# Preparing the feed-forward's rows inside the second attention

## The chip, the cores and the metric

The kernel runs on one core of a Trainium2 chip. The core has a matrix engine (PE, TensorE, with its weight loads shown apart as PEld), a vector engine (DVE, VectorE), an activation engine (ACT, ScalarE), a general engine (POOL, GpSimd) and a queue engine (SP, SyncE) that issues transfers. Each engine runs its own list of instructions in order; engines wait for one another on semaphores. The metric is the time of one execution in microseconds (us), the median of several runs.

## What is computed

Sixteen batches of 128 rows by 256 columns pass two layers. Layer 0 is a cross-attention and a mixture of experts. Layer 1 is an attention over three streams of context with relative positions, and a feed-forward with rounded weights and activations. Each stage adds its result to its input. The change touches the last two stages. Before its first product the feed-forward normalises each row and rounds it:

```python
def _layernorm(x, axis=-1, eps=1e-05):
    m = jnp.mean(x, axis=axis, keepdims=True)
    v = jnp.var(x, axis=axis, keepdims=True)
    return (x - m) / jnp.sqrt(v + eps)

def act_quant(x):
    scale = 127.0 / jnp.clip(jnp.max(jnp.abs(x), axis=-1, keepdims=True), 1e-05)
    return jnp.clip(jnp.round(x * scale), -128, 127) / scale
```

Then come a product to 1024 columns, a convolution of three taps along the rows, silu, a second rounding, and a product back to 256 columns. The kernel keeps the rounded rows as whole numbers in bf16, which holds them exactly, and one unit (peak / 127) per row, which is multiplied in later.

## The kernel before

The stages follow one another, with a barrier between the second attention (`attention1`) and the feed-forward (`feed_forward`). In both, every engine has a function `steps(b, ...)` that holds its part of one step of a pipeline over the batches, called for each b: the first and last steps written out, those in the middle in a loop on the chip over pairs of batches (p is 0 for an even b and 1 for an odd one). The order of the calls inside `steps` is the order of the engine's work. `there(b)` leaves out what lies outside the 16 batches.

**The second attention, step b.** PE does scores(b) in two halves, between them the transposes of the probabilities of batch b-1, then their weighted sums (`attend`, L1730), in odd steps the text keys of the next pair of batches (`projected`, L1681), then `bands(b-1)` (L1642), `rows(b+2)`, `output(b-1)` (L1744, L1747), `queries(b+2)` (L1692) and `distances` (L1704). VectorE does `rows(b+2)`, which adds the experts' output to x2 in two passes (L1830, L1832) and takes its statistics, then `ends(b-1)` (L1890), `less_max` of both halves (L1863 to L1871) with `rows_normal(b+2)` between them, `shares` of both halves (L1880 to L1884), and `output(b-1)` (L1897), which writes x3, the feed-forward's input. POOL does `inverse_std(b+2)`, two gathers, `normalise` of both halves (L1456: the probabilities times the shares), `tails` (L1463) and `residual(b+1)` (L1450: x2 plus a bias to x2b). ACT empties PSUM for PE and does the exponentials (`exps`, L1568): in odd steps between the copies of `projected`, otherwise behind the copies of `bands` and `rows`; then it copies `queries` and does `windows`. SP stores the probabilities (`prob_out`), then x3 (`store`), reads the probabilities back in a sheared form (`band_in`), which PE's `bands` of the next step waits for, and loads the bias of a later batch (`rel_in`).

Three waits matter. L1832 of `rows(b+2)` waits for `residual(b)`, since it writes where that one reads. `residual(b+1)` waits for the x3 of `output(b-1)`. `normalise` waits for `shares`.

**The feed-forward.** PE's step b is `convolve(b+1)` first half (L2203), `highest(b)` (L2211), `hidden(b+2)` (L2190), `output(b-1)` (L2221), `scales(b)` (L2215), `convolve(b+1)` second half and `transposes(b+3)` (L2181, L2183). ACT does silu (L2140), the rounding of the hidden columns (`whole_columns`, L2151) and the copies of the transposed rows and units (`rows_sb`, L2129, and `steps_sb`, L2134), which `highest` and `hidden` wait for. VectorE does the maximum of the hidden values (L2281), their scaling and the output. Between these the normalising of later rows goes through three engines: statistics (L2250, L2255) on VectorE, 1/std (L2088 to L2090) on POOL, the normalising pass xn (`normal`, L2119) on ACT, the peak and the unit (`units`, L2260 to L2264) on VectorE, the rounding pass (`whole_rows`, L2124) on ACT and the integer rows xi (L2269) on VectorE, which `transposes` waits for. The first batch can only begin with its load behind the barrier (L2055), and ACT's first work also waits for the load of the convolution's bias (L2066).

Of the kernel before, what the change touches and what calls it, by code (L numbers as in the profile page):

```python
# [23 lines left out]
ALU = mybir.AluOpType  # L24
# [1116 lines left out]
LOOP_END = NPAIR - 2  # L1141

# [36 lines left out]
def attention1(nc, t, shared):  # L1179

    with ExitStack() as ctx:
# [44 lines left out]
        x3 = [sb(f"c_x3{p}", [P, D]) for p in two]  # L1226
        stat = [sb(f"c_stat{p}", [P, 6]) for p in two]
# [67 lines left out]
        names = "filled emptied pick x2 var rstd xn x2b s_mm s_sub s_exp share soft tails bandv pv_mm o_sb y_mm x3"  # L1295
        g = {n: sem("c_" + n) for n in names.split()}
        l_front, l_sum, l_pool = (sem("cl_" + n) for n in "front sum pool".split())
# [12 lines left out]
        def by_batch(steps):  # L1310


            def run(eng):
                for b in range(2):
                    steps(b, 0, b, b == 0, False)
                with eng.Fori(1, LOOP_END) as i:
                    for p in range(2):
                        steps(i * 2 + p, i, p, False, False)
# [4 lines left out]
        def there(b):  # L1323

            return not isinstance(b, int) or b < NB

# [6 lines left out]
        def _(sp):  # L1333
# [69 lines left out]
            def steps(b, i, p, first, last):  # L1403
# [14 lines left out]
                prob_out(b, i, p)  # L1418
                if not first:
# [5 lines left out]
            by_batch(steps)(sp)  # L1425
            store(NB - 1, 1)
# [4 lines left out]
        def _(pool):  # L1431
# [33 lines left out]

            for p in two:
                gather(p, p)
            for h in two:
# [27 lines left out]
        def _(act):  # L1496
# [87 lines left out]
            act.wait_ge(s_clear, 4)  # L1584
# [9 lines left out]
            for out in s_kout[0] + s_kout[1]:  # L1594
                act.wait_ge(out, 16 * (MT1 // 2))

# [5 lines left out]
            def steps(b, i, p, first, last):  # L1602
# [3 lines left out]
                if p == 1 and there(b + 2):  # L1606
# [3 lines left out]
                    exps(b, p, 1)  # L1610
                if not first:
# [203 lines left out]
        def _(dve):  # L1815
# [82 lines left out]

            for p in two:
# [7 lines left out]
            dve.wait_ge(s_clear, 4)  # L1907
# [51 lines left out]
def feed_forward(nc, t, shared, out):  # L1959


    with ExitStack() as ctx:
# [23 lines left out]
        x_in = [sb(f"d_x{p}", [P, D]) for p in two]  # L1986
        x_res = [sb(f"d_xr{p}", [P, D]) for p in two]
# [5 lines left out]
        unit1 = [sb(f"d_unit1{p}", [P, 1]) for p in two]  # L1993
        rnd = sb("d_rnd", [P, D])
# [496 lines left out]
```

## Time and profile before

| what | us |
|---|---|
| median of 3 runs | 1089.26 (1087.37 to 1092.2) |
| the profiled execution | 1095.1 |
| its span, first to last instruction | 1093.3 |
| PE busy | 953.1 (87%) |
| VectorE busy | 592.3 (54%) |
| ACT busy | 477.6 (44%) |
| POOL busy | 353.3 (32%) |

The profile is of one execution, so durations and sums go with its own time. The loop of the second attention runs from about 600 us to 956 us, the feed-forward from 958 us to the end. A row of the timeline gives the start, the busy time, the engine, the line of the code, the operation with what it writes and reads, and in brackets how long the engine stood idle before it and what ended that.

### The profile page before, as it was taken

The page shows a single profiled execution, that of the slowest core. Times are in us where ns is not written, and L with a number is a line of the kernel's source. Part 1 is how long each engine was busy: PE and PEld are TensorE (multiplying, and loading weights), DVE is VectorE, ACT ScalarE, POOL GpSimd, SP SyncE. Part 2 cuts the span into 40 slices and gives each one's busy share as a digit, 9 for nine tenths or more (in the row PEclk, how much of TensorE's full clock was granted, in tenths as well). Part 3 has the DMA queues.
Part 4 walks back from the last instruction along what each step waited for, and adds up shares of the span by engine and source line. Part 5 has one row for each costly group of instructions (what it writes and reads, how often), then busy time and mean ns, then how long its engine had stood idle before and what let it go on. Part 6 is the DMA issues. An engine that isn't in the chain of part 4 may idle for free. (4 is left out here: it accounts for less than half of the span.)

```text
span 1093.3 us, 25030 instructions
## 1 busy us (share of the span) xinstructions
PE 953.1 (87%) x8084; PEld 744.7 (68%) x8085; DVE 592.3 (54%) x1463; ACT 477.6 (44%) x1149; POOL 353.3 (32%) x498
## 2 busy tenths in 40 slices
PE   4989999728999999969989889999999997758885
PEld 4778888614566666647365778888888885547774
DVE  3677886633233333321102777677677756249895
ACT  2777786502222222213332444444445343247774
POOL 1244553421122122134000535544554542221110
PEclk9999998759999999989989989999999999869997
DMA  4544654337411111136755388798698875111111
GB/s 147 174 152 152 193 163 136 126 111 277 133 46 44 47 44 43 48 88 214 275 182 190 121 198 215 196 248 208 177 250 210 196 199 136 38 36 54 59 55 40
DMA packets 193669, 153.60 MB, mean 140 GB/s; under 512 B 130368, under 2 KB 176960, under 8 KB 193472
## 3 DMA queue, kind: packets, MB, share of 16 engines
q1 hardware_dynamic: 173568, 93.70, 32.9%
q10 hardware_dynamic: 16960, 50.61, 12.6%
q0 software_dynamic: 3072, 8.39, 2.5%
q8 instruction: 41, 0.67, 0.2%
q14 instruction: 28, 0.23, 0.1%
HBM read 84.84 MB, written 67.83 MB: 140 GB/s over the span
## 5 line engine op out<-in xcount | busy, mean ns | idle before, releaser
L1456 POOL TENSOR_TENSOR c_soft<-c_soft,c_share 128x616 f32<-128x616 f32 (+2 forms) x96 | 71.8, 776 | 137.6 <-DVE c_share L1884 135.7
L961 POOL TENSOR_TENSOR b_up<-b_up,b_gate 128x512 f32<-128x512 f32 x39 | 49.5, 1269 | 189.6 <-DVE b_up L1088 189.6
L1022 PE MATMUL b_G<-moe_w,b_rowsT 128*128 x156 | 75.8, 609 | 3.2 <-ACT b_rowsT L970 2.9
L1053 PEld LDWEIGHTS b_Y<-moe_w,b_hidT 128*128 128x128 f32 x312 | 59.2, 190 | 25.2 <-issue 19.2
L1053 PE MATMUL b_Y<-moe_w,b_hidT 128*128 x312 | 73.8, 379 | 0.8 <-ACT b_hidT L986 0.8
L1022 PE MATMUL b_U<-moe_w,b_rowsT 128*128 x156 | 73.4, 593 | 0.0
L502 PE MATMUL a_M<-early 128*128 128x128 f32 x512 | 68.9, 299 | 4.4 <-ACT early L411 3.2
L433 ACT ACTIVATE early<-a_S,early 128x128 f32<-128x128 f32 x256 | 70.6, 431 | 2.5 <-DVE early L674 2.5
L502 PEld LDWEIGHTS a_M<-early 128*128 128x128 f32 x512 | 66.3, 213 | 5.5 <-DMA early<-in_L_wvT 3.6
L1692 PE MATMUL c_T<-c_xT,early 128*128 128x128 f32 x512 | 64.6, 288 | 3.5 <-ACT c_xT L1503 3.5
L1692 PEld LDWEIGHTS c_T<-c_xT,early 128*128 128x128 f32 x512 | 64.0, 204 | 4.9 <-ACT c_xT L1503 4.2
L1085 DVE TENSOR_TENSOR b_gate<-b_G,moe_b 128x512 f32<-128x512 f32 x39 | 27.0, 692 | 71.8 <-PE b_G L1022 71.0
L1744 PE MATMUL c_O<-early,c_attT 128*128 128x256 f32 x256 | 65.2, 413 | 0.0
L970 ACT ACTIVATE b_rowsT<-b_RT 128x256 f32<-128x256 f32 x39 | 15.0, 384 | 109.5 <-PE b_RT L1013 109.5
L1503 ACT ACTIVATE c_qT<-c_T 128x512 f32<-128x512 f32 x32 | 19.1, 597 | 93.9 <-PE c_T L1692 93.8
L1503 ACT ACTIVATE c_pT<-c_T 128x512 f32<-128x512 f32 x64 | 36.2, 596 | 51.2 <-PE c_T L1642 48.9
L1744 PEld LDWEIGHTS c_O<-early,c_attT 128*128 128x128 f32 x256 | 52.9, 212 | 8.0
L986 ACT ACTIVATE b_hidT<-b_HT 128x512 f32<-128x512 f32 x39 | 23.3, 597 | 78.0 <-PE b_HT L1044 78.0
L1088 DVE TENSOR_TENSOR b_up<-b_U,moe_b 128x512 f32<-128x512 f32 x39 | 27.0, 692 | 55.3 <-PE b_U L1022 55.2
L2203 PE MATMUL d_CV<-d_hp,ffn_tap 64*64 64x128 f32 x1536 | 50.5, 277 | 0.2
L1880 DVE TENSOR_REDUCE c_total<-c_soft 128x8 f32<-128x616 f32 (+2 forms) x96 | 42.6, 500 | 9.9 <-ACT c_soft L1568 9.9
L674 DVE TENSOR_REDUCE early<-a_S 128x4 f32<-128x512 f32 x64 | 41.0, 682 | 12.9 <-remote 7.4
(233 smaller groups left out, 2199.1 us busy)
## 6 DMA issues: line engine op xcount, KB each, us to landing
rel_windows<-c_relw ACTq DMA_DIRECT2D x32, 816.0 KB
c_bias<-rel_windows SPq DMA_DIRECT2D x16, 616.0 KB
prob_rows<-c_soft SPq DMA_DIRECT2D x16, 616.0 KB, 5.8
moe_w<-in_L_Wl SPq DMA_DIRECT2D x16, 512.0 KB
values<-c_soft ACTq DMA_DIRECT2D x15, 512.0 KB, 3.0
b_rows<-expert_lists SPq DMA_DIRECT2D x39, 128.0 KB, 2.1
expert_out<-b_out SPq DMA_DIRECT2D x39, 128.0 KB
c_v<-values SPq DMA_DIRECT2D x16, 308.0 KB
```

The lines of the kernel that those rows point to most:

```text
L433: ins = nc.scalar.activation(soft[p][h][:, u, m, :], S[j][:, m, :], ACT.Exp, bias=top[:, j, m:m + 1])
L502: ins = nc.tensor.matmul(out[:, m * P:(m + 1) * P], w[:, c, m * P:(m + 1) * P], src[c], start=(c == 0), stop=(c == KD - 1))
L674: ins = nc.vector.tensor_reduce(top[:, j, :], S[j][:, :, :], X, ALU.max, negate=True)
L961: nc.gpsimd.tensor_tensor(up[p][:, :], up[p][:, :], gate[p][:, :], ALU.mult).then_inc(g["hid"], 1)
L1022: ins = nc.tensor.matmul(dst[p][:, :], rowsT[p][:, c, :], w, start=(c == 0), stop=(c == KD - 1))
L1053: ins = nc.tensor.matmul(Y[:, :], hidT[p][:, k, :], w, start=(k == 0), stop=(k == KH - 1))
L1456: ins = nc.gpsimd.tensor_tensor(soft[p][:, hs, a:z], soft[p][:, hs, a:z], share[:, s, hs].unsqueeze(2).to_broadcast([P, HS, z - a]), ALU.mult)
L1503: nc.scalar.activation(dst, view(T[k]), ACT.Copy, **kw).then_inc(g["emptied"], 1)
L1692: ins = nc.tensor.matmul(bank[:, j * P:(j + 1) * P], wq[:, c, m * P:(m + 1) * P], xT[:, c, :], start=(c == 0), stop=(c == KD - 1))
L1744: nc.tensor.matmul(y, attT[:, m, :], wo[:, m, :], start=(m == 0), stop=False)
L1880: ins = nc.vector.tensor_reduce(total[:, s, hs], soft[p][:, hs, a:z], X, ALU.add)
L2203: ins = nc.tensor.matmul(region[c:c + HALF, :], tap[r:r + HALF, m, k, :], hp[p][r:r + HALF, m, k:k + P], start=(k == 0), stop=(k == 2), ti ...
```

## The change

Normalising, peak, unit and rounding of batches 0 to 13 move from the feed-forward into the second attention, two steps behind the batch that the step works on: step b does them for batch b-2. The integer rows are stored to memory in bf16 by SP (`packed_out`), and the units stay in SBUF. The feed-forward loads the integer rows where it loaded x3 for this, copies the unit on POOL (`unit_in`), and its `transposes` waits for that load. The rows of batches 0 and 1 are loaded by SP at the end of the attention, before its last store. Batches 14 and 15 are normalised in the feed-forward as before. In both stages two batches move from the loop on the chip to steps that are written out.

```diff
# attention1, SP
+            def packed_out(b, i, p):
+                apart(sp, g["packed"], b + 1)
+                sp.dma_start(rows_of(t["packed"], b), packed[p][:, :]).then_inc(s_packed[p], 16)
...
                 prob_out(b, i, p)
+                if back(b - 2):
+                    packed_out(b - 2, i - 1, p)
                 if not first:
                     store(b - 1, 1 - p)
                 band_in(b, i, p)
# attention1, POOL
+            def next_std(b):
+                apart(pool, g["xn3"], b)
+                apart(pool, g["var3"], b + 1)
+                lk3.begin(b)
+                lk3(nc.gpsimd.tensor_scalar(rstd3[:, 0:1], agg3[:, 1:2], EPS, None, ALU.add))
+                lk3(nc.gpsimd.tensor_tensor(rstd3[:, 1:2], rstd3[:, 0:1], shared["mhalf"][:, :], ALU.pow))
+                nc.gpsimd.tensor_scalar(rstd3[:, 2:3], agg3[:, 0:1], rstd3[:, 1:2], -1.0, ALU.mult, ALU.mult).then_inc(g["rstd3"], 1)
...
                     gather(b + 3, 1 - p)
+                if back(b - 2):
+                    next_std(b - 2)
                 for h in range(2):
                     normalise(b, p, h)
# attention1, ACT
+            def next_normal(b, p):
+                act.wait_ge(g["rstd3"], b + 1)
+                since(act, g["rnd3"], b)
+                nc.scalar.activation(xn3[:, :], x3[p][:, :], ACT.Identity, bias=rstd3[:, 2:3], scale=rstd3[:, 1:2]).then_inc(g["xn3"], 1)
+
+            def next_whole(b):
+                act.wait_ge(g["inv3"], b + 1)
+                since(act, g["packed"], b)
+                nc.scalar.activation(rnd3[:, :], xn3[:, :], ACT.Identity, bias=round_up[:, 0:1], scale=inv3[:, 0:1]).then_inc(g["rnd3"], 1)
...
                     exps(b, p, 0)
                     projected(kT, PAIR_TILES[2:])
                     exps(b, p, 1)
+                if back(b - 2):
+                    next_normal(b - 2, p)
                 if not first:
                     bands()
...
                     queries(p)
+                if back(b - 2):
+                    next_whole(b - 2)
+                if there(b + 2):
                     windows(b + 2, i + 1, p)
# attention1, VectorE
+            def next_stats(b, p):
+                norm3.begin(b)
+                since(dve, g["rstd3"], b)
+                dve.wait_ge(g["x3"], b + 1)
+                norm3(nc.vector.bn_stats(stat3[:, :], x3[p][:, :]))
+                nc.vector.bn_aggr(agg3[:, :], stat3[:, :]).then_inc(g["var3"], 1)
+
+            def next_units(b):
+                unit3_l.begin(b)
+                dve.wait_ge(g["xn3"], b + 1)
+                unit3_l(nc.vector.tensor_reduce(peak3[:, :], xn3[:, :], X, ALU.max, apply_absolute_value=True))
+                unit = units3[:, bass.ds(b, 1)]
+                unit3_l(nc.vector.tensor_scalar(unit, peak3[:, :], FLOOR, 1.0 / LEVELS, ALU.max, ALU.mult))
+                since(dve, g["rnd3"], b)
+                nc.vector.reciprocal(inv3[:, :], unit).then_inc(g["inv3"], 1)
+
+            def next_whole(b, i, p):
+                dve.wait_ge(g["rnd3"], b + 1)
+                since(dve, s_packed[p], 16 * i)
+                nc.vector.tensor_scalar(packed[p][:, :], rnd3[:, :], -ROUND, LEVELS, ALU.add, ALU.min).then_inc(g["packed"], 1)
...
                     rows(b + 2, i + 1, p)
+                if back(b - 2):
+                    next_stats(b - 2, p)
                 if not first:
                     ends(b - 1, 1 - p)
                 less_max(b, i, p, 0)
                 if there(b + 2):
                     rows_normal(b + 2, p)
                 less_max(b, i, p, 1)
+                if back(b - 2):
+                    next_units(b - 2)
                 for h in range(2):
                     shares(b, p, h)
+                if back(b - 2):
+                    next_whole(b - 2, i - 1, p)
                 if not first:
                     output(b - 1, i - 1 + p, 1 - p)
# attention1, SP, after the last step
+            for p in two:
+                sp.wait_ge(s_packed[p], 16 * (AHEAD // 2))
+                sp.dma_start(shared["packed"][p][:, :], rows_of(t["packed"], p)).then_inc(shared["s_packed"][p], 16)
             store(NB - 1, 1)
# feed_forward, SP
             def load(b, p):
-                since(sp, g["xn"], b - 1)
-                sp.dma_start(x_in[p][:, :], rows_of(t["x3"], b)).then_inc(s_in[p], 16)
+                since(sp, g["row1_mm"], b - 1)
+                sp.dma_start(packed[p][:, :], rows_of(t["packed"], b)).then_inc(s_in[p], 16)
...
-            load(0, 0)
             sp.dma_start(cbias[:, :], t["L1_conv_b"]).then_inc(s_w, 16)
+            for k in two:
+                sp.dma_start(x_in[k][:, :], rows_of(t["x3"], AHEAD + k)).then_inc(s_last, 16)
# feed_forward, POOL
+            def unit_in(b, p):
+                apart(pool, g["row1_mm"], b - 1)
+                nc.gpsimd.tensor_copy(unit1[p][:, :], shared["units"][:, bass.ds(b, 1)]).then_inc(g["unit1"], 1)
# feed_forward, PE
+            def transposes(b, i, p):
+                at_end = isinstance(b, int) and b >= AHEAD
+                rows = packed_last[p] if at_end else packed[p]
+                if at_end:
+                    pe.wait_ge(g["xi"], b - AHEAD + 1)
+                else:
+                    pe.wait_ge(s_in[p], 16 * (i + 1))
+                    pe.wait_ge(g["unit1"], b + 1)
```

Here AHEAD is 14. The feed-forward's statistics, normalising, units and rounding remain for the two last batches, in its steps 0 to 3.

## Rows read from the trace of the kernel before

**Rows 1.** Busy time (instructions) by engine in two stretches: length, PE, PEld, DVE, ACT, POOL.

```profile
790.00:840.00 50.00, 48.62 (x434) 42.86 (x432) 33.57 (x70) 23.50 (x44) 27.49 (x30) 1.00 0.84 219
...
985.00:1048.00 63.00, 53.18 (x1169) 45.92 (x1171) 57.08 (x128) 46.18 (x127) 12.38 (x38) 1.00 0.19 58
```

**Rows 2.** Waits of VectorE, 600 to 900 us: in total, times, longest.

```profile
DVE c_x L1832 <- POOL c_x2b L1450: 50.1, 13, 5.8
...
DVE c_total L1880 <- ACT c_soft L1568: 5.1, 6, 1.7
```

**Rows 3.** Timelines of VectorE, then ACT, then POOL, odd step of the attention.

```profile
794.25 0.48 DVE L1832 SCALAR_TENSOR_TENSOR c_x<-c_y,weights,c_x 128x256 f32<-128x256 f32 x1 [4.33 <-POOL c_x2b L1450]
...
804.39 1.33 DVE L1880 TENSOR_REDUCE c_total<-c_soft 128x8 f32<-128x616 f32 x3
...
809.96 0.42 DVE L1897 TENSOR_TENSOR c_x<-c_O,c_x2b 128x256 f32<-128x256 f32 x1 [1.13 <-PE c_O L1747]
...
815.01 0.48 DVE L1832 SCALAR_TENSOR_TENSOR c_x<-c_y,weights,c_x 128x256 f32<-128x256 f32 x1 [3.50 <-POOL c_x2b L1450]
...
804.51 1.06 ACT L1568 ACTIVATE c_soft<-c_soft 128x1024 f32<-128x1024 f32 x1 [0.26 <-DVE c_soft L1871]
...
806.59 4.52 POOL L1456 TENSOR_TENSOR c_soft<-c_soft,c_share 128x616 f32<-128x616 f32 x6 [7.36 <-DVE c_share L1884]
811.19 3.02 POOL L1463 TENSOR_TENSOR c_far<-c_soft,const 128x1232 f32<-128x1232 f32 x1
```

**Rows 4.** Timeline of VectorE, the even step that follows.

```profile
825.72 1.34 DVE L1880 TENSOR_REDUCE c_total<-c_soft 128x8 f32<-128x616 f32 x3 [0.59 <-ACT c_soft L1568]
...
836.44 0.49 DVE L1832 SCALAR_TENSOR_TENSOR c_x<-c_y,weights,c_x 128x256 f32<-128x256 f32 x1 [4.32 <-POOL c_x2b L1450]
```

**Rows 5.** Timeline, the last step of the attention (b = 15).

```profile
931.17 1.34 DVE L1880 TENSOR_REDUCE c_total<-c_soft 128x8 f32<-128x616 f32 x3 [0.73 <-ACT c_soft L1568]
```

**Rows 6.** One line's instructions: duration in ns, least, median and most; first, last start.

```profile
L1830 DVE SCALAR_TENSOR_TENSOR c_x<-c_y,weights,c_x x16: 471/598/1329, 490.9 to 873.0; 128x256 f32<-128x256 f32 x16
```

**Rows 7.** Timeline, the start of the feed-forward.

```profile
958.20 0.34 SPq L2055 DMA_DIRECT2D d_x<-rows_after_attention  x1
...
960.24 0.43 DVE L2250 BATCH_NORM_STATS2 d_stat<-d_x 128x6 f32<-128x256 f32 x1 [4.27 <-DMA d_x<-rows_after_attention]
960.70 0.18 DVE L2255 BATCH_NORM_AGGREGATE d_agg<-d_stat 128x2 f32<-128x6 f32 x1
...
962.34 0.60 ACT L2119 ACTIVATE d_xn<-d_x,d_rstd 128x256 f32<-128x256 f32 x1 [13.40 <-POOL d_rstd L2090]
...
965.47 0.28 DVE L2269 TENSOR_SCALAR d_xi<-d_rnd 128x256 bf16<-128x256 f32 x1
...
966.84 0.38 ACT L2129 ACTIVATE d_xiT<-d_R 128x256 bf16<-128x256 bf16 x1 [1.73 <-PE d_R L2183]
...
969.20 1.22 DVE L2275 TENSOR_TENSOR d_hp<-d_H,d_row 128x1024 f32<-128x1024 f32 x1 [2.67 <-PE d_H L2190]
...
971.87 2.84 PE L2203 MATMUL d_CV<-d_hp,ffn_tap 64*64 64x128 f32 x48
```

**Rows 8.** Timeline of VectorE, the feed-forward: one peak, and the maximum of six batches.

```profile
991.13 0.39 DVE L2260 TENSOR_REDUCE d_peak<-d_xn 128x1 f32<-128x256 f32 x1
...
991.82 1.22 DVE L2281 TENSOR_REDUCE d_top<-d_act 128x128 f32<-128x1024 f32 x1
...
998.65 1.22 DVE L2281 TENSOR_REDUCE d_top<-d_act 128x128 f32<-128x1024 f32 x1
...
1020.21 1.22 DVE L2281 TENSOR_REDUCE d_top<-d_act 128x128 f32<-128x1024 f32 x1 [0.82 <-issue]
...
1034.43 1.22 DVE L2281 TENSOR_REDUCE d_top<-d_act 128x128 f32<-128x1024 f32 x1 [0.54 <-issue]
...
1061.52 1.22 DVE L2281 TENSOR_REDUCE d_top<-d_act 128x128 f32<-128x1024 f32 x1
...
1068.23 1.22 DVE L2281 TENSOR_REDUCE d_top<-d_act 128x128 f32<-128x1024 f32 x1 [0.56 <-ACT d_act L2140]
```

More of the change, by code:

```diff
@@ L1226, in attention1 @@
         x3 = [sb(f"c_x3{p}", [P, D]) for p in two]
+        stat3, agg3, rstd3 = sb("c_stat3", [P, 6]), sb("c_agg3", [P, 2]), sb("c_rstd3", [P, 3])
+        xn3, rnd3 = sb("c_xn3", [P, D]), sb("c_rnd3", [P, D])
+        peak3, inv3, round_up = (sb(f"c_{n}", [P, 1]) for n in ("peak3", "inv3", "round"))
+        packed = [sb(f"c_packed{p}", [P, D], BF16) for p in two]
+        units3 = shared["units"]
         stat = [sb(f"c_stat{p}", [P, 6]) for p in two]
@@ L1294, in attention1 @@
         s_x3 = [sem(f"c_x3out{p}") for p in two]
-        names = "filled emptied pick x2 var rstd xn x2b s_mm s_sub s_exp share soft tails bandv pv_mm o_sb y_mm x3"
+        s_packed = [sem(f"c_packed_out{p}") for p in two]
+        names = "filled emptied pick x2 var rstd xn x2b s_mm s_sub s_exp share soft tails bandv pv_mm o_sb y_mm x3 var3 rstd3 xn3 inv3 rnd3 packed"
         g = {n: sem("c_" + n) for n in names.split()}
-        l_front, l_sum, l_pool = (sem("cl_" + n) for n in "front sum pool".split())
+        l_front, l_sum, l_pool, l_norm3, l_unit3, l_pool3 = (sem("cl_" + n) for n in "front sum pool norm3 unit3 pool3".split())
         l_softs = [sem(f"cl_soft{h}") for h in range(2)]
@@ L1313, in run @@
             def run(eng):
-                for b in range(2):
-                    steps(b, 0, b, b == 0, False)
-                with eng.Fori(1, LOOP_END) as i:
+                for b in range(4):
+                    steps(b, b // 2, b % 2, b == 0, False)
+                with eng.Fori(2, LOOP_END) as i:
                     for p in range(2):
@@ L1325, in there, with back @@
             return not isinstance(b, int) or b < NB
+        def back(b):
+            return not isinstance(b, int) or b >= 0
         def rows_of(d, b):
@@ L1986, in feed_forward @@
         x_in = [sb(f"d_x{p}", [P, D]) for p in two]
+        packed, s_in = shared["packed"], shared["s_packed"]
+        packed_last = [sb(f"d_packed{p}", [P, D], BF16) for p in two]
         x_res = [sb(f"d_xr{p}", [P, D]) for p in two]
@@ L2027, in run @@
             def run(eng):
-                for b in range(-5, 4):
+                for b in range(-3, 4):
                     steps(b, b // 2, b % 2)
-                with eng.Fori(2, NB // 2 - 3) as i:
+                with eng.Fori(2, NB // 2 - 4) as i:
                     for p in range(2):
                         steps(i * 2 + p, i, p)
-                for b in range(NB - 6, NB + 1):
+                for b in range(NB - 8, NB + 1):
                     steps(b, b // 2, b % 2)
@@ L2095, in output_step @@
                 nc.gpsimd.tensor_scalar(step[p][:, :], unit2[:, :], wunit[:, 1:2], None, ALU.mult).then_inc(g["step"], 1)
+            for p in two:
+                unit_in(p, p)
             nc.gpsimd.tensor_copy(ident_b[:, :], ident).then_inc(s_id, 1)
@@ L2105, in steps @@
                     output_step(b, p)
-                if there(b + 5):
-                    inverse_std(b + 5)
+                if not isinstance(b, int) or 2 <= b + 5 < AHEAD:
+                    unit_in(b + 5, 1 - p)
+                if last(b):
+                    inverse_std(b)
             by_batch(steps)(pool)
@@ L2323, in steps @@
                     hidden(b + 2, p)
-                if there(b + 5):
-                    done = stats(b + 5, i + 2 + p, 1 - p)
+                if last(b):
+                    done = stats(b)
                 if there(b):
                     scaled(b, p)
-                if there(b + 3):
-                    whole_rows(b + 3, 1 - p)
+                if last(b - 2):
+                    whole_rows(b - 2)
                 if there(b - 1):
                     output(b - 1, i - 1 + p, 1 - p)
-                if there(b + 5):
-                    variance(b + 5, done)
-                if there(b + 4):
-                    units(b + 4, p)
+                if last(b):
+                    variance(b, done)
+                if last(b - 1):
+                    units(b - 1)
             by_batch(steps)(dve)
@@ L2416, in build @@
         shared["ffn_unit"] = sb("ffn_unit", [P, 2])
+        shared["packed"] = [sb(f"ffn_packed{p}", [P, D], BF16) for p in range(2)]
+        shared["units"] = sb("ffn_units", [P, NB])
+        shared["s_packed"] = [ctx.enter_context(nc.semaphore(f"s_ffn_packed{p}")) for p in range(2)]
         layer1(nc, t, shared, out)
```

77 lines of the change are left out of this document (41 added, 36 removed).

## The prediction

> **What bounds the kernel now.** I read the busy shares of two stretches first, then VectorE's waits, then the timeline of two batches of the second attention, then the start and the rhythm of the feed-forward. In the attention PE is busy 48.62 of 50 us and VectorE 33.57; in the feed-forward VectorE is busy 57.08 of 63 us [rows 1]. Read as shares, the attention has VectorE time to spare and the feed-forward has none. The waits say something else: in the attention VectorE waited 13 times for POOL's c_x2b, 50.1 us in all [rows 2]. An engine that is idle a third of the time and still always waits for the same partner may stand in a ring.
>
> The ring is seen in the odd step of [rows 3]. VectorE's second sum of `rows` (L1832) starts at 794.25, released by POOL. From there VectorE works through stats, `ends`, both halves of `less_max` and reaches `shares` at 804.39, 10.14 us without a wait. Its shares release POOL's `normalise`, POOL goes on to `tails` at 811.19 and to `residual`, and that releases the next L1832 at 815.01: 20.76 us, closed. The even step takes 815.01 to 836.44 [rows 3, 4], 21.43 us, with one wait inside: 0.59 us for the exponentials, which ACT does there behind the copies of `bands` and `rows`. Pair: 42.19 us. So VectorE's 3.5 to 4.3 us before L1832 are no spare time: they are POOL's part of the same ring, and whatever is put between L1832 and the end of `shares` makes a step longer by its whole length.
>
> **What is added to the attention.** Batches 0 to 13 are done in steps 2 to 13 (six even, six odd) and in steps 14 and 15. Prices are those of the same instructions in the feed-forward.
>
> next_stats stands between the stats of `rows` and `ends`, inside the ring: 960.24 to the end of the aggregate at 960.88 [rows 7], 0.64 us.
>
> next_units stands between `less_max` and `shares`, inside the ring: from the peak at 991.13 to the next instruction at 991.82 [rows 8], 0.69 us.
>
> What next_units waits for: xn3, from ACT's next_normal. In an even step ACT does it behind `attended`, before `bands`, early enough. In an odd step the order of ACT is exps(b,0), projected, exps(b,1), next_normal; and exps(b,1) can only start when `less_max` of the second half is done. So VectorE, with `shares` of both halves queued behind it, stands for one exponential and one normalising pass: exponential from 804.51 for 1.06 us [rows 3], then 0.60 [rows 7], to about 806.15, against 804.39 where `shares` starts now: 1.75 us. POOL's next_std comes behind the two gathers, some microseconds ahead of that; I cost it at nothing.
>
> Odd steps: 0.64 + 0.69 + 1.75 = 3.08 each, times six = 18.5 us. Even steps: 1.33 each, 8.0 for six, but these steps have waits for ACT in front of `shares` that swallow it: 5.1 us in six waits, the longest 1.7 [rows 2], which is 0.37 more than can be swallowed. 8.0 - 5.1 + 0.37 = 3.2 us. Bounds 0 (the waits lengthen with the step) and 8.0 (they vanish anyway).
>
> next_whole on VectorE stands behind `shares`, outside the chain from L1832 to `shares`, but `output` is queued behind it, and POOL's `residual(b+1)` waits for the x3 of that output (`since x3`). ACT's next_whole comes only after the two copies of `queries`. Today output runs at 809.96, before `tails` starts [rows 3]. After the change it comes some 5 us later, while `tails` runs or right at its end. If it is done by then, it costs nothing; if VectorE's pass can only start when `tails` ends, `residual` waits for it and for output: 0.28 [rows 7] + 0.42 [rows 3] with issue, about 0.75 us per step, 9 us for twelve. The row that bears on it is the spread of L1830, the neighbouring VectorE pass that also runs beside POOL: 471 ns at the least, 598 in the middle, 1329 at the most [rows 6]; the same instruction is stretched when POOL is in the middle of one of its own. Its middle is nearer to the free end and its longest nearer to a full wait, so I take half, 4.5 us; bounds 0 and 9.
>
> On this the Trainium skill ("SBUF — State Buffer", section Who interferes with whom) says that VectorE and GpSimd share a port pair as an exclusive lock, taken by a VectorE tensor_scalar in a two-port mode, and that the later one fully blocks. The trace's spread of L1830 agrees that something of the kind happens here; by the rule the term would be the whole 9 us and not half.
>
> Steps 14 and 15: there ACT does the exponentials behind `bands`, so VectorE waits in front of `shares` anyway: 0.73 us in step 15 [rows 5], against 0.69 for next_units; next_normal is done before the bands arrive. Cost nothing; if that cover were gone, 1.3 us a step. Steps 0 and 1 get nothing. The waits of next_std on POOL stand in front of `normalise`, which waits for `shares` anyway. On SP, packed_out waits for next_whole with store and band_in queued behind it; band_in waits for the landing of prob_out, several microseconds longer, so nothing is added. The packed rows are 64 KB per batch (128 x 256 in bf16), about a tenth of the probabilities that prob_out stores (128 x 1232 in f32): nothing, at most a few tenths where the band is late.
>
> Sum for the attention: 18.5 + 3.2 + 4.5 = +26.2 us (18.5 to 35.5).
>
> **What leaves the feed-forward.** Start: today the load is issued at 958.20 and its data used at 960.24, a landing of 2.04; then comes the chain of normalising, and xiT is copied at 966.84 [rows 7]. After it, the rows and units are there and only the small load of the bias stands in front of ACT. By the same landing ACT starts at about 960.3: 6.5 us earlier. The first convolution starts at 971.87 although its input was ready at 970.42 [rows 7], because the transposes of batch 1 waited for xi; that wait goes too. Together about 7.8 us; bounds 6.5 and 8.2.
>
> Rhythm: no gain. From 991.82 to 998.65 a batch with all the normalising takes 6.83 us; from 1061.52 to 1068.23, where no normalising is left in any engine, 6.71 [rows 8]. The ring there is PE (highest, hidden, output, convolve), ACT (silu, whole, xiT, row1) and PE again, and nothing moved is in it. The loop has one turn less: two batches with a turn took 14.22 (1020.21 to 1034.43), two without it 13.4 to 13.7 [rows 8]: 0.7 us. Together -8.5 us (-6.5 to -10, the latter with 0.12 us for each of ten batches).
>
> **Sum.** +26.2 - 8.5 = +17.7 us, bounds +8.5 and +29. The profiled execution took 1095.1 us (span 1093.3), so it would be 1112.8. The median of the runs shown is 1089.26, lower by 5.8; the difference carried over gives **1107 us**, and 1098 to 1118 for the bounds.
>
> **Rivals.** A, the attention absorbs it. If POOL's `residual` were not what VectorE waits for because of the ring but a spare wait, all that VectorE gets more would vanish in the 50.1 us [rows 2]; then -8.5 alone is left: 1081 us. It decides at whether L1832 still waits 3 us or more with an unchanged distance between batches. For it: VectorE's third of idle time [rows 1]. Against it: POOL's instruction before the release depends on this very step's shares [rows 3]. Chance 0.09. The Trainium skill ("Perfetto Trace Analysis", section Optimization Strategy) speaks for A: it advises interleaving regimes whose most-contended engines differ. The busy shares of the trace agree that they differ; the closed ring speaks against the gain.
>
> B, the feed-forward is bound by VectorE as its 57.08 of 63 us suggest [rows 1]. Then each of some eleven batches behind the start gives back 0.64 + 0.69 + 0.28 = 1.6 us, 17.7 us more, and the kernel ends at 1089, no change. Against it: 6.71 without that work [rows 8]. Chance 0.07.
>
> C, slower still: output's delay makes a second ring over PE's queries, ACT's next_whole, output and `residual`, and PE, which now stands idle for the band in each pair, runs the work behind it at the lower clock. That adds to every pair and ends above 1118. Chance 0.08.
>
> My forecast, 1098 to 1118: chance 0.76. The range is 1088 to 1118; it takes in B and leaves out A and C, 0.17. A measurement of this kernel can tell about 0.5% (5.4 us) from no change: faster 0.09 (A), same 0.07 (B), slower 0.84.
>
> **What would show it.** Right: odd steps some 3 us longer from L1832 to L1832, even ones about 1; VectorE waiting 1.7 us for ACT's xn3 in odd steps, before L1880; the waits for ACT in even steps gone; L1832 still released by POOL; PE idle more, at the band; the first convolution of the feed-forward 7.8 us after its start sooner, later batches still 6.7 to 6.9 us apart. Wrong: an attention pair still near 42 us (A), a feed-forward rhythm near 5.5 us (B), or `residual` released by x3 with a wait much above 0.75 us (C).

## The result and the profile after the change

The changed kernel takes 1103.18 us (median of 10 runs, 1100.02 to 1105.61), the kernel before 1089.17 beside it: ratio 1.0124, 95% interval 1.0101 to 1.0148, slower by 1.2%. The forecast was 1107. The profiled execution took 1104.9 us, span 1103.1, 9.8 us above that of before. Where they lie, by the starts of the rows' second sum (L1832 before, L1879 after), the last output of the attention and the end:

| stretch | before | after | difference |
|---|---|---|---|
| start to the second sum of step 2 | 643.85 | 641.07 | -2.8 |
| eleven steps, to that of step 13 | 235.05 | 259.71 | +24.7 |
| from there to the last output of the attention | 76.65 | 75.75 | -0.9 |
| from there to the end (feed-forward) | 137.75 | 126.57 | -11.2 |

The first line holds no changed work; executions differ there by that much. They differ in the second line too: a run further down ("The loop alone") has the same attention as the kernel before, and its eleven steps took 233.18 us. Against that one the change adds 26.5 us, so the second line is known to about 2 us. The forecast for lines 2 and 3 was +26.2, for line 4 -8.5.

Busy time in a stretch of each half, the answer to [rows 1] (length; PE, PEld, DVE, ACT, POOL; granted clock, DMA share, GB/s):

```profile
790.00:840.00 50.00, 46.08 (x358) 40.43 (x358) 37.05 (x81) 23.40 (x43) 24.04 (x30) 0.91 0.78 197
1000.00:1060.00 60.00, 51.01 (x1136) 44.59 (x1133) 48.72 (x81) 38.03 (x109) 5.15 (x20) 1.00 0.17 52
```

In the attention VectorE does more and TensorE less, at a lower granted clock (0.91 against 1.00); in the feed-forward VectorE is no longer full, and TensorE is as busy as before (85% against 84%).

VectorE's waits after the change (600 to 920 us: total, times, longest) and GpSimd's and TensorE's that grew:

```profile
DVE c_packed L1967 <- ACT c_rnd L1637: 40.6, 11, 5.9
DVE c_x L1879 <- POOL c_x2b L1469: 13.3, 11, 5.8
DVE c_peak L1958 <- ACT c_xn L1632: 9.9, 6, 1.9
...
DVE c_total L1927 <- ACT c_soft L1600: 1.4, 3, 1.0
...
POOL c_x2b L1469 <- DVE c_x L1944: 6.2, 9, 1.1
...
PE c_T L1689 <- DMA c_band<-prob_rows: 17.9, 5, 5.0
```

TensorE's wait for the band in the kernel before (600 to 900 us):

```profile
PE c_T L1642 <- DMA c_band<-prob_rows: 6.9, 5, 3.1
```

Of the 50.1 us for c_x2b and the 5.1 for the exponentials [rows 2], 13.3 and 1.4 are left. VectorE now stands for the rounded rows (c_rnd), but that is behind the shares, where it stood before too. The stand that is new ahead of the shares is the one for c_xn: six odd steps, 9.9 us.

An odd step (timelines of VectorE, ACT, GpSimd), the answer to [rows 3]:

```profile
805.68 0.48 DVE L1879 SCALAR_TENSOR_TENSOR c_x<-c_y,weights,c_x 128x256 f32<-128x256 f32 x1 [0.82 <-POOL c_x2b L1469]
...
806.84 0.43 DVE L1952 BATCH_NORM_STATS2 c_stat<-c_x 128x6 f32<-128x256 f32 x1
...
818.05 0.42 DVE L1958 TENSOR_REDUCE c_peak<-c_xn 128x1 f32<-128x256 f32 x1 [1.61 <-ACT c_xn L1632]
818.67 0.15 DVE L1960 TENSOR_SCALAR ffn_units<-c_peak 128x1 f32 x1 [0.20 <-DVE c_peak L1958]
...
819.00 1.32 DVE L1927 TENSOR_REDUCE c_total<-c_soft 128x8 f32<-128x616 f32 x3
...
825.84 2.91 DVE L1967 TENSOR_SCALAR c_packed<-c_rnd 128x256 bf16<-128x256 f32 x1 [2.42 <-ACT c_rnd L1637]
828.67 0.41 DVE L1944 TENSOR_TENSOR c_x<-c_O,c_x2b 128x256 f32<-128x256 f32 x1
...
830.27 0.48 DVE L1879 SCALAR_TENSOR_TENSOR c_x<-c_y,weights,c_x 128x256 f32<-128x256 f32 x1 [0.72 <-POOL c_x2b L1469]
...
816.47 1.06 ACT L1600 ACTIVATE c_soft<-c_soft 128x1024 f32<-128x1024 f32 x1 [1.02 <-DVE c_soft L1918]
817.43 0.58 ACT L1632 ACTIVATE c_xn<-c_x,c_rstd 128x256 f32<-128x256 f32 x1
...
821.18 4.52 POOL L1475 TENSOR_TENSOR c_soft<-c_soft,c_share 128x616 f32<-128x616 f32 x6 [9.11 <-DVE c_share L1931]
825.78 2.82 POOL L1482 TENSOR_TENSOR c_far<-c_soft,const 128x1232 f32<-128x1232 f32 x1
829.23 0.91 POOL L1469 TENSOR_TENSOR c_x2b<-c_x,c_bo 128x256 f32<-128x256 f32 x1 [0.63 <-DVE c_x L1944]
```

The step is 24.59 us against 20.76. The ring is followed as before: statistics 806.84 to 807.47 (0.63), the stand for the normalised rows 1.61, peak to shares 818.05 to 819.00 (0.95), then GpSimd; and between the end of the tails and the next L1879 it is 1.67 us (828.60 to 830.27) where it was 0.80 (814.21 to 815.01), 0.87 more. Sum 4.06, less 0.20 by which the tails were shorter here: 3.86, and the step is 3.83 longer. The even step behind it, 830.27 to 853.35, took 23.08 against 21.43. Mean of five odd steps 24.19 (20.79 before), of four even ones 23.07 (21.59).

Note L1967, the bf16 rows. It takes 0.28 us alone and 2.91 here: it starts at 825.84, just behind the start of GpSimd's tails, and ends at 828.75, just behind their end, 828.60. Nine of the fourteen such passes in the trace start while the tails run. They last 0.55 to 2.91 us, and each ends 0.14 to 0.16 us behind the tails. Output and residual are queued behind.

The start of the feed-forward (SyncE, ACT and TensorE), the answer to [rows 7], then two neighbouring maxima of the hidden values (L2377 here, L2281 before), the answer to [rows 8]:

```profile
979.19 0.33 SPq L2146 DMA_DIRECT2D d_cbias<-in_L_conv_b  x1
...
980.86 0.38 ACT L2219 ACTIVATE d_xiT<-d_R 128x256 bf16<-128x256 bf16 x1 [9.89 <-PE d_R L2281]
...
984.57 2.84 PE L2301 MATMUL d_CV<-d_hp,ffn_tap 64*64 64x128 f32 x48 [0.63 <-DVE d_hp L2371]
...
1004.37 1.22 DVE L2377 TENSOR_REDUCE d_top<-d_act 128x128 f32<-128x1024 f32 x1
1011.23 1.22 DVE L2377 TENSOR_REDUCE d_top<-d_act 128x128 f32<-128x1024 f32 x1
```

From the first issue to the first convolution it is 5.38 us, before 13.67: 8.29 less. From the first to the last of the 16 maxima it is 99.76 us, before 101.75: 1.99 less. The uneven intervals of before (7.01, 7.64, 7.34, 6.99) are gone, the middle ones all lie between 6.71 and 6.87. From the last maximum to the end it is 11.35, before 12.40. The eight output products of batch 14, before and after the change:

```profile
1082.78 1.89 PE L2221 MATMUL d_Y<-ffn_w,d_gi 128*128 128x256 bf16 x8
```

```profile
1093.63 1.05 PE L2319 MATMUL d_Y<-ffn_w,d_gi 128*128 128x256 bf16 x8 [0.28 <-DVE d_gi L2399]
```

The granted clock around them is 0.50 before (1082 to 1085 us), the lower of its two levels, and 1.00 after (1091 to 1095 us).

### The profile page after: what moved, and what is told of

Read it like the earlier page. It is cut to its first block and busy times, and to the rows that moved or that the text cites. A ratio compares the mean times of both kernels' runs of the same rounds, so it can differ in the third digit from the quotient of the medians.

```text
span 1103.1 us, 24882 instructions
## 1 busy us (share of the span) xinstructions
PE 959.4 (87%) x8084; PEld 749.0 (68%) x8085; DVE 603.7 (55%) x1463; ACT 477.0 (43%) x1149; POOL 357.5 (32%) x513
## 3 DMA queue, kind: packets, MB, share of 16 engines
q10 hardware_dynamic: 16960, 50.61, 12.6%
## 5 line engine op out<-in xcount | busy, mean ns | idle before, releaser
L1791 PE MATMUL c_O<-early,c_attT 128*128 128x256 f32 x256 | 72.3, 447 | 0.0
L1791 PEld LDWEIGHTS c_O<-early,c_attT 128*128 128x128 f32 x256 | 58.4, 234 | 10.0
L545 PE MATMUL a_M<-const,early 128*128 128x128 f32 x256 | 38.0, 291 | 10.3 <-issue 4.9
```

Of the source, the lines that this page charges most:

```text
L545: ins = nc.tensor.transpose(M[k % 2][:, m * P:(m + 1) * P], soft[p][k // 2][:, k % 2, m, :], ident)
L1791: nc.tensor.matmul(y, attT[:, m, :], wo[:, m, :], start=(m == 0), stop=False)
```

## The experiments

Lengths of the steps come from each run's profile, times from its runs beside the kernel before. "Eleven steps" are those of the table above.

| kernel | eleven steps | odd | even | ratio of time (95%) |
|---|---|---|---|---|
| before | 235.05 | 20.79 | 21.59 | 1 |
| changed | 259.71 | 24.19 | 23.07 | 1.0124 (1.0101 to 1.0148) |
| moved work left out | 236.88 | 20.78 | 22.16 | 0.9903 (0.9874 to 0.9933) |
| normalising first | 251.21 | 22.93 | 22.94 | 1.0073 (1.0048 to 1.0098) |
| peak and unit behind the shares | 244.23 | 22.36 | 22.13 | 1.0022 (0.9999 to 1.0046) |
| bf16 rows behind the output | 258.41 | 24.51 | 22.66 | 1.0120 (1.0090 to 1.0151) |
| bf16 rows by ScalarE | 258.78 | 24.81 | 22.46 | 1.0145 (1.0117 to 1.0172) |
| TensorE's wait filled | 257.32 | 24.08 | 22.65 | 1.0165 (1.0136 to 1.0193) |
| three moves | 252.65 | 24.37 | 21.35 | 1.0069 (1.0039 to 1.0100) |
| three moves, rows by ScalarE | 242.75 | 21.70 | 21.68 | 1.0002 (0.9971 to 1.0034) |
| the same, normalising last | 241.49 | 21.52 | 21.94 | 1.0030 (1.0011 to 1.0049) |
| the same, between the queries | 234.56 | 20.82 | 21.05 | 0.9949 (0.9926 to 0.9971) |

**The moved work left out.** The calls of next_stats, next_std, next_normal, next_units and both next_whole are taken out of the steps of the changed kernel. The bf16 rows and the units are constants there, so the output of this run is not the layer's. Of VectorE's three calls two:

```diff
-                if back(b - 2):
-                    next_stats(b - 2, p)
...
-                if back(b - 2):
-                    next_units(b - 2)
```

> The changed kernel with the seven moved steps of the attention's loop left out (statistics, reciprocal deviation, normalising, peak and unit, both halves of the rounding); the bf16 rows and the units are constants, filled once, and still go out to memory and back, so the output is not the reference's. Theory (the whole loss of the changed kernel is the seven steps' place on VectorE's ring): the attention steps are as long as before (odd 20.8, even 21.4 to 22.2 us), and only the feed-forward's gain is left, by my forecast 8.5 us (1080.7 by the median of 1089.2), by the changed kernel's profile 11.2 us (1078). Rival (the rows' way through memory, or a lower clock, takes part of the attention's loss): steps 0.5 us or more above before's, 1083 or more.

Measured 0.9903, 10.5 us less than before. The attention is back within 1.8 us in eleven steps (3.7 against the run of the loop alone; step 4 took 24.09 us, 2.8 more than before); the feed-forward (last output to end) takes 126.83, as in the changed kernel. So the rows' way through memory costs the attention at most a few microseconds, and the feed-forward's side alone is worth about 11 us, not 8.5.

**The loop alone.** In the kernel before:

```diff
-                with eng.Fori(2, NB // 2 - 3) as i:
+                with eng.Fori(2, NB // 2 - 4) as i:
...
-                for b in range(NB - 6, NB + 1):
+                for b in range(NB - 8, NB + 1):
```

> The kernel before with one turn less in the feed-forward's loop and two more batches written out, as the change has it, and nothing else. Forecast's step: one loop turn less saves 0.7 us (intervals of the peak reductions that hold a turn of the loop last 7.64 and 7.34 us beside 6.8), ratio 0.9994. Rival (the long intervals come from the normalising work that lies in the rhythm, not from the loop): the intervals' sum stays at 101.75 us in the profile, ratio 1.000; and if all of the 2.0 us by which the changed kernel's rhythm is shorter is the loop's, the sum falls to 99.8.

Measured 0.9993 (0.9971 to 1.0015); the sixteen maxima span 101.13 us instead of 101.75. One turn less is worth 0.6 us, as forecast; the long interval at the loop stays:

```profile
1003.99 1.22 DVE L2281 TENSOR_REDUCE d_top<-d_act 128x128 f32<-128x1024 f32 x1
1011.61 1.22 DVE L2281 TENSOR_REDUCE d_top<-d_act 128x128 f32<-128x1024 f32 x1 [0.82 <-issue]
```

7.62 us. The changed kernel has as many turns and no such interval, so the other 1.4 us of the shorter rhythm goes with the instructions that left it.

**Normalising first.** In the changed kernel ScalarE's call moves:

```diff
                 if not first:
                     behind(b - 1)
+                if back(b - 2):
+                    next_normal(b - 2, p)
                 if p == 1 and there(b + 2):
...
                     exps(b, p, 1)
-                if back(b - 2):
-                    next_normal(b - 2, p)
```

> The changed kernel, but ScalarE normalises the rows right behind the attended values' copies, ahead of the projected keys' copies and both exponentials (in even steps it stands there already). Theory (the peak's 1.6 us stand in odd steps comes from ScalarE's order alone): odd steps shorter by 1.6 us each, even ones unchanged: 6 x 1.6 = 9.6, some 1093.6 by the median of 1103.2. Rival (ScalarE's exponentials come later by the moved instruction's 0.5 us, and the shares wait for them instead): 3 us or less, 1100 or more.

Odd steps fell by 1.26 us, even ones stayed, the stand for c_xn is gone. The eleven steps are 8.5 us shorter by the profiles. In time 0.5% (5.6 us) came back, less than the 9.6 expected; the intervals of the two ratios are wide enough for anything from 2 to 9 us. That the stand costs time is shown, its size only within these bounds.

**Peak and unit behind the shares.**

```diff
-                if back(b - 2):
-                    next_units(b - 2)
                 for h in range(2):
                     shares(b, p, h)
+                if back(b - 2):
+                    next_units(b - 2)
```

> The changed kernel, but VectorE does the peak, the unit and its reciprocal behind both shares instead of ahead of them. Theory (what stands between less_max and the shares lies on the ring, what stands behind the shares lies in VectorE's hole ahead of the rows' second sum): an odd step gets shorter by the 1.6 us that VectorE stood for ScalarE's normalised rows and the 0.95 us of the three instructions, an even one by 0.95 us less the wait for the exponentials that comes back (before, 5.1 us over six even steps; after, 1.4): 6 x 2.55 + 6 x 0.95 - 3.7 = 17 us, 1086 by the median of 1103.2. Rival (the bound has moved on to TensorE's queries and the output's wait, or it is VectorE's busy time that counts): at most 3 us, 1100 or more.

Odd steps -1.83, even ones -0.94, eleven steps -15.5 us, in time 1.0% (11 us). Same instructions, same engines, same busy time: only the side of the shares on which they stand has changed. That rules out busy time as the cause. The even steps gave back all of their 0.95, the odd ones 0.72 less than the 2.55 expected. There another wait grew: GpSimd's residual for the output, 11.5 us in twelve steps (6.2 in nine in the changed kernel), with next_whole still ahead of the output. In the two odd steps where it is still 0.6 us, a step takes 21.9 and 22.0 us; in the three where it is 1.1 to 1.5 us, 22.3 to 23.0. Of the 17 us expected, 11 show in the time.

**The bf16 rows behind the output, or by ScalarE.** First two calls of VectorE change places; then ScalarE writes the rows itself and VectorE's next_whole is deleted:

```diff
+                act.wait_ge(g["rnd3"], b + 1)
+                since(act, s_packed[p], 16 * i)
+                nc.scalar.activation(packed[p][:, :], rnd3[:, :], ACT.Identity, bias=round_down[:, 0:1]).then_inc(g["packed"], 1)
```

> The changed kernel, but VectorE writes the bf16 rows (next_whole) behind the output instead of ahead of it. Theory (GpSimd's residual waits for the output, and the output for next_whole, which itself lasts up to 2.9 us beside a GpSimd instruction): the waits of the residual for the output, 6.2 us in nine steps of the changed kernel, go, and 4.5 to 6 us of the time with them: 1097 to 1098.7 by the median of 1103.2. Rival (the output would come no earlier because it waits for TensorE, or next_whole in its new place delays the rows' two sums by as much): within 1.5 us of 1103.

> The changed kernel, but ScalarE writes the bf16 rows itself, right behind its rounding (subtracting the rounding constant; the cap at the largest level, which no rounded value passes, is dropped), so VectorE's next_whole is gone: no stand for the rounded rows ahead of the output, and no instruction that lasts up to 2.9 us beside GpSimd. Theory (the residual starts 0.63 us behind the tails' end only because the output is late, and without next_whole neither the output nor the two row sums stand behind it): steps shorter by some 0.6 us, 12 of them, 7 us: ratio to the kernel before 1.0055, 1095 to 1097 by the median of 1103.2. Rival (as in the run with next_whole behind the output, the time goes into the next wait, ScalarE's second 0.6 us pushing the windows and the next step's copies): ratio 1.010 or more.

Both gave nothing: 1.0120 and 1.0145. The residual's wait for the output is gone in both, and the even steps are 0.4 and 0.6 us shorter; the odd ones are longer by 0.3 and 0.6. With the rows behind the output (ACT, then VectorE, an odd step):

```profile
815.65 0.43 ACT L1535 ACTIVATE c_kT<-c_T 128x308 f32<-128x308 f32 x1 [0.41 <-PE c_T L1728]
815.97 1.05 ACT L1600 ACTIVATE c_soft<-c_soft 128x1024 f32<-128x1024 f32 x1
816.92 0.59 ACT L1632 ACTIVATE c_xn<-c_x,c_rstd 128x256 f32<-128x256 f32 x1
...
817.54 0.42 DVE L1958 TENSOR_REDUCE c_peak<-c_xn 128x1 f32<-128x256 f32 x1 [2.33 <-ACT c_xn L1632]
```

In the changed kernel the second exponential waited 1.02 us for VectorE. Here it waits for nothing of VectorE; it stands in ScalarE's order behind the copies of the projected keys, which wait for TensorE. VectorE reaches the peak sooner and stands there longer, 13.1 us in six steps (15.9 with the rows by ScalarE) instead of 9.9. I read from this that a second ring lies beside VectorE's in the changed kernel, nearly as long: TensorE's key projection, the copies, the second exponential, the normalised rows, the peak, the shares, GpSimd. By these rows, what is taken off the first alone is lost to the second; no run shortens the second alone. For the rows by ScalarE a rival stands beside it: ScalarE's second instruction stands ahead of the windows' copies, and TensorE waits for them there in nearly every step, which it does not in the changed kernel:

```profile
PE c_T L1693 <- ACT c_relw L1592: 4.7, 11, 0.5
```

**TensorE's wait filled.** In the changed kernel, TensorE, ahead of the even steps' wait for the band:

```diff
+                n, bank = turn()
+                if p == 1:
+                    for k in range(20):
+                        nc.tensor.transpose(bank[:, (k % 4) * P:(k % 4 + 1) * P], ident, ident)
                 pe.wait_ge(g["bandv"], b + 1)
```

> The changed kernel, with 20 transposes of the identity matrix, which nothing reads, on TensorE ahead of each even step's wait for the band; they take 3.0 us by the 0.15 us of a band's transpose, and TensorE stands 3.6 us there. Theory (the pair of steps is bound by a second ring, two steps long: the odd step's probabilities out to memory and back as the band in 11.3 us, TensorE's output, queries and key projection, ScalarE's exponentials and normalised rows, VectorE's peak, the shares, GpSimd; and that ring is long because the granted clock falls after TensorE's stand): the clock stays at 1.0, TensorE's work behind the band is some 2.5 us shorter in a pair, and the pair of 47.6 us falls to about 45: six times 2.5, 15 us, ratio to the kernel before 0.998 to 1.003. Rival 1 (VectorE's own ring alone sets the pair): pair 47.2 to 47.6, ratio 1.010 or more. Rival 2 (the clock does not depend on that stand): as rival 1 or slower, clock 0.93 in the pairs as before.

This was my theory of the second ring, with the clock as its cause, and it fell. One pair of the changed kernel, then two of this one (windows: length; busy time and instructions of PE, PEld, DVE, ACT, POOL; granted clock, DMA share, GB/s):

```profile
782.62:830.27 47.65, 43.88 (x357) 38.34 (x357) 34.90 (x77) 21.64 (x41) 24.05 (x30) 0.93 0.75 198
```

```profile
779.38:827.03 47.65, 44.81 (x368) 39.34 (x367) 34.70 (x77) 21.58 (x40) 24.03 (x30) 0.96 0.76 191
827.03:873.47 46.44, 43.49 (x372) 38.19 (x368) 34.88 (x76) 21.59 (x40) 23.89 (x30) 1.00 0.76 198
```

The clock is back at 1.00 in four of five pairs, and the pairs are 46.0 to 47.7 us (46.7 to 47.7 in the changed kernel), not 45; the time is no shorter (1.0165). That is what rival 1 said, VectorE's own ring alone. The 20 transposes took 2.40 us and TensorE still stood for the band behind them, 2.62 and 1.17 us in the two pairs shown, but the clock was back. So the lower clock goes with the longer steps and hardly lengthens them.

**Three moves, and where the bf16 rows are written.** Normalising first, peak and unit behind the shares, and the statistics between the two row sums, where VectorE stood for GpSimd anyway; once with VectorE's next_whole as in the changed kernel, once with ScalarE writing the rows. The third move (in `rows`, the passed call stands between the two sums):

```diff
-                    rows(b + 2, i + 1, p)
-                if back(b - 2):
-                    next_stats(b - 2, p)
+                    rows(b + 2, i + 1, p, lambda: next_stats(b - 2, p) if back(b - 2) else None)
```

> Three moves at once in the changed kernel: ScalarE normalises ahead of the projected keys, VectorE does peak, unit and reciprocal behind the shares, and the statistics between the two row sums, where VectorE waits for GpSimd's residual anyway. VectorE's next_whole stays ahead of the output. Theory (each instruction taken off VectorE's ring gives back its own length): against the run with the units behind the shares (ratio 1.0022) another 0.63 us in 12 steps, 7.6 us: ratio 0.995, 1080.5 by that run's median of 1088.2. Rival (the shares now wait for ScalarE's exponentials, as in the kernel before, or the hole is full): 3 us or less, ratio 1.000 or more.

> The three moves of the run off the ring, and ScalarE writes the bf16 rows itself, so no added instruction is left on VectorE's ring or ahead of the output. Theory (the ring is all that the changed kernel lost): attention steps within 0.3 us of the run with the moved work left out, ratio 0.990 to 0.993, 1077 to 1081. Rival (some of the loss is busy time of ScalarE and VectorE or a lower clock, not place): steps 0.7 us or more above it, ratio 0.998 or more.

The even steps of the first are back at 21.35, but the odd ones take 24.37, and the ratio is 1.0069, worse than with one move. An odd step of it (ACT, TensorE, VectorE, GpSimd):

```profile
801.92 0.60 ACT L1632 ACTIVATE c_xn<-c_x,c_rstd 128x256 f32<-128x256 f32 x1 [3.17 <-POOL c_rstd L1493]
...
802.89 3.99 PE L1728 MATMUL c_T<-c_cT,early 128*128 128x154 f32 x16 [2.49 <-ACT c_kT L1535]
...
817.74 0.29 DVE L1968 TENSOR_SCALAR c_packed<-c_rnd 128x256 bf16<-128x256 f32 x1 [6.47 <-ACT c_rnd L1637]
...
818.51 0.73 POOL L1469 TENSOR_TENSOR c_x2b<-c_x,c_bo 128x256 f32<-128x256 f32 x1 [3.01 <-DVE c_x L1945]
```

ScalarE stands 3.17 us for GpSimd's deviation, which comes behind two gathers; the keys' copies are queued behind that, so TensorE's projection stands 2.49; so the queries and the rounded rows are late; VectorE stands 6.47 for them with the output queued behind, and the residual waits 3.01 for the output. From the queries on, these are the links of rival C's ring; the stand for the deviation at its head comes from the early normalising. With the rows written by ScalarE its last two links are cut and the odd steps fall to 21.70: in this setting the rows written by VectorE ahead of the output cost 9.9 us more in eleven steps than by ScalarE, in the changed kernel nothing.

**The last two orders of ScalarE.** The same, with the normalising back behind both exponentials; and then with the two rounding instructions between the copies of the two halves of the queries instead of ahead of the windows:

```diff
-            def queries(p):
+            def queries(p, between=None):
                 for u in two:
+                    if u and between:
+                        between()
```

> As the run with no added instruction left on VectorE's ring (peak and unit behind the shares, statistics between the row sums, bf16 rows by ScalarE), but ScalarE normalises where the changed kernel does, behind both exponentials. Theory (in the two runs with the early normalising ScalarE stands up to 3.2 us for GpSimd's reciprocal deviation, and the keys' copies, the exponentials and TensorE's key projection are queued behind it; peak and unit behind the shares need no early rows): odd steps from 21.7 to 20.8 to 21.0 us, the pair from 43.4 to 42.5, 5 us in six pairs: ratio 0.993 to 0.997. Rival (ScalarE's order is not what the early normalising costs): ratio 1.000 as before.

> As the run with the normalising last, and ScalarE rounds and writes the bf16 rows between the two copies of the queries, where it waits 1.2 us for TensorE, instead of ahead of the windows. Theory (TensorE is busy over 95% of an attention step and stands 0.5 us in nearly every step for the windows' copies that the two instructions push back, 4.6 us in the stretch): those waits go, ratio 0.988 to 0.993, 1076 to 1081. Rival (the second copy of the queries comes later by what no longer stands ahead of the windows): the same as the run with the normalising last, within 0.002.

> The same kernel as the run with ScalarE's two instructions between the queries' copies, beside other runs of the kernel before. That run gave 0.9949 (0.9926 to 0.9971), while its profile has the attention as long as before and the feed-forward 11.6 us shorter, which alone would be 0.989 to 0.990 (the run with the moved work left out gave 0.9903). Theory (nothing of the moved work is left on any ring): 0.990. Rival (some 5 us are lost where the profile compared does not show it): 0.995 again.

The first gave no time (1.0030), although the odd steps are 0.2 us shorter: the order of the normalising is not what was left. The second did: eleven steps 234.56 and 234.70 us in the two runs, as before the change, and 0.9949 and 0.9948 (0.9918 to 0.9979). VectorE stands ahead of the second sum again, as in [rows 2]:

```profile
DVE c_x L1887 <- POOL c_x2b L1469: 27.9, 9, 4.6
```

What had been left was the wait of TensorE for the windows' copies, in nearly every step (normalising last):

```profile
PE c_T L1693 <- ACT c_relw L1592: 4.6, 11, 0.5
```

Between the queries' copies this wait does not occur, and the steps are 6.9 us shorter in eleven, 2.8 of them in one step (step 4, 23.51 to 20.73). This version is faster than both kernels. The version with three moves and the rows by ScalarE had come out as its rival said (1.0002: busy time or clock, not place). The last one has the same instructions on the same engines, and its steps are as long as before: what was left there was place, too.

By the profiles it should be 0.990, as with the work left out; 0.995 was measured twice. Part of these 5 us may be the profile compared, which is of a long execution (1095.1 us, median 1089.3): against the profile of the loop alone (1085.9 us, median 1086.6) the eleven steps are 1.4 and 1.5 us longer in the two runs, not 0.5 and 0.3 shorter. One step stands out: step 12, the first behind the loop on the chip, takes 24.5 and 24.1 us (21.9 before). The rest stays open.

## Why the forecast was right, and where it was not

Right: the ring. What stands between the second row sum and the shares lengthens the step by its length, though VectorE is idle a third of the time; moving it behind the shares gives most of it back (0.94 of 0.95 us in even steps, 1.83 of 2.55 in odd ones). Rival A, for which the advice of the Trainium skill ("Perfetto Trace Analysis", section Optimization Strategy) spoke, is out: the pair rose from 42.19 to 47.67. Rival B is out: the rhythm stayed at 6.7 to 6.9.

Term by term, the forecast against the profile:

- next_stats 0.64: 0.63.
- the stand for the normalised rows 1.75: 1.65 (9.9 in six).
- next_units 0.69: 0.95. The price was read in a step that is written out. From the peak to the reciprocal it is 0.61 us there and 0.63 in the attention's written-out steps, but 0.87 in the eight steps of the loop on the chip, where the unit waits 0.20 us for the peak. Why it does so in the loop, no run shows.
- even steps, 8.0 less 5.1 that their waits swallow: only 3.7 was swallowed (1.4 of 5.1 is left), and six even steps grew by 7.65 us. This step was too low, by 2 us with the next term's share taken off, and by 4 against the run of the loop alone, in which the same six steps are 9.5 us shorter than after the change.
- the output behind next_whole, half of 0.75 a step, 4.5 us: wrong both ways. In the profile of the change it stands at full length, 0.87 us in the step shown and 8.6 in the eleven, mostly because next_whole lasts until GpSimd's instruction ends. Here the rule of the Trainium skill ("SBUF — State Buffer", section Who interferes with whom) was nearer than my half; the 2.91 us row agrees with it. But taken away alone it gives back nothing, by my reading because the second ring is nearly as long. A sum over one ring can't say this.
- attention in all +26.2: +23.8. Of the forecast 22.7 lies in the eleven steps, which came out at +24.7. The other 3.5, nearly all for step 13, came out at -0.9 (+1.3 against the run of the loop alone); why, no run shows.
- feed-forward -8.5: -11.2, and this is the step that failed most. Start -7.8: -8.3 to the first convolution. Loop -0.7: -0.6 when done alone. "Rhythm: no gain" was wrong: 1.4 us beyond the loop. The end was not costed: -1.0.

That the sum came out 4 us from the median is in part luck: terms missed by 2 to 4 us in both directions. Together +17.7 was forecast, +12.6 shows in lines 2 to 4 of the table, and 14.0 in the medians. Rival C was no fiction. In the changed kernel the residual is released by the output in nine steps, with at most 1.1 us of wait, and the clock falls to 0.93; with peak and unit behind the shares that wait grows to 2.5 us, and with three moves to 3.5. In the changed kernel it did not set the pair, and the time stayed below 1118.

## What to carry to other kernels

Work moved into an engine's idle time costs nothing only on the idle side of the ring: find the instruction that its partner waits for, and put added work behind it. Where a change adds a ring nearly as long as the first, undoing one part can show nothing; several must be moved at once, and each with what is queued behind its waits. On an engine that is busy for 97% of a step, as TensorE here (40.8 of 42.0 us in a pair of the last version), half a microsecond of another engine's queue was paid in full: waits of 4.6 us went, and eleven steps were 6.9 us shorter.

## What was not expected of the hardware

A VectorE pass that writes bf16 rows from f32 took 0.28 us alone and up to 2.91 us when it started just behind a GpSimd instruction of 2.82 us; it ended 0.15 us behind it. The granted clock fell to 0.93 to 0.96 in the pairs in which TensorE stood 3.5 to 5.0 us for the band (in the kernel before it stood 0.7 to 1.6 us in such pairs, at 1.00), and holding it at 1.00 with idle work shortened the eleven steps by 2.4 us and the time by nothing. Profiled executions and medians of the same kernels differ by several microseconds (the kernel before: 1095.1 and 1089.2), so terms of one or two microseconds are read from the steps and not from the time.
